# Products into an unread PSUM bank while TensorE waits, in a two-layer Fourier convolution

**Trace summary.** The page is one execution under the profiler, slowest core; times in us unless marked ns, Lnnn a source line. Parts: engine busy times, 40 slices in busy tenths (PEclk is TensorE's granted clock), DMA queues, the critical chain, the costliest instruction groups (busy, mean ns, idle before and its releaser), DMA issues. The chain is left out here.

```text
span 344.7 us, 8155 instructions; the slowest of 8 cores (333.9 to 344.7 us)
## 1 busy us (share of the span) xinstructions
PE 276.4 (80%) x3260; PEld 171.2 (50%) x3260; DVE 227.4 (66%) x761; ACT 166.0 (48%) x290; POOL 91.0 (26%) x95
## 2 busy tenths in 40 slices
PE   0566867781986679999999999987696787999991
PEld 0112511261443378988787877833343534545450
DVE  0068929974612374248789499989785965995941
ACT  1021412144223185678785655563454755676552
POOL 0000000001300011878678887890010300000000
PEclk9998989898799875999999999996899568888888
DMA  7997999999999993669796875367086144878777
GB/s 201 301 317 250 280 330 326 351 342 334 315 334 326 330 340 139 196 168 366 222 348 209 286 273 198 114 204 290 1 243 260 33 118 130 318 323 330 286 323 291
DMA packets 14522, 89.18 MB, mean 259 GB/s; under 512 B 1908, under 2 KB 2516, under 8 KB 6868
## 3 DMA queue, kind: packets, MB, share of 16 engines
q1 hardware_dynamic: 14484, 88.65, 75.9%
HBM read 68.20 MB, written 18.87 MB: 253 GB/s over the span
## 5 line engine op out<-in xcount | busy, mean ns | idle before, releaser
L1146 POOL TENSOR_TENSOR tiles<-tiles,act_out 128x512 f32<-128x512 f32 x64 | 80.4, 1272 | 25.0 <-ACT act_out L1107 24.5
L1034 PE MATMUL Rp<-Wskip,xts 128*128 128x128 f32 x512 | 71.9, 285 | 1.8 <-PEq L603 1.8
L1034 PEld LDWEIGHTS Rp<-Wskip,xts 128*128 128x128 f32 x512 | 69.3, 200 | 5.8 <-issue 1.9
L227 DVE BATCH_NORM_STATS2 bst<-tiles 128x6 f32<-128x64 f32 (+1 forms) x352 | 57.3, 245 | 7.2 <-POOL tiles L1146 7.2
L227 DVE BATCH_NORM_STATS2 rows<-tiles 128x6 f32<-128x256 f32 x128 | 42.3, 415 | 27.2 <-DMA tiles<-in_x 27.2
L180 PE MATMUL Yp<-tiles,tab 128*64 128x512 f32 x128 | 37.0, 731 | 24.6 <-DMA Rt<-in_tab_r 12.7
L1107 ACT ACTIVATE act_out<-Rp,itau 128x512 f32<-128x512 f32 x64 | 43.7, 685 | 20.8 <-PE Rp L1046 19.8
L1297 PE MATMUL Rp<-tiles,Wskip 32*64 32x512 f32 x448 | 36.1, 762 | 1.8 <-DVE S L1385 1.8
L180 PEld LDWEIGHTS Yp<-tiles,tab 128*64 128x64 f32 x128 | 10.3, 166 | 49.7 <-issue 19.5
L595 DVE STREAM_TRANSPOSE tiles<-tiles 128x512 f32<-128x512 f32 x56 | 34.6, 677 | 0.0
L464 ACT ACTIVATE xts<-Yp 128x512 f32<-128x512 f32 x16 | 9.6, 598 | 50.8 <-PE Yp L180 50.8
(11 more groups left out here) (170 smaller groups left out, 315.4 us busy)
## 6 DMA issues: line engine op xcount, KB each, us to landing
tiles<-in_x SPq DMA_DIRECT2D x11, 2048.0 KB, 18.9
xts<-in_xt SPq DMA_DIRECT2D x32, 512.0 KB, 5.1
tiles<-in_fw SPq DMA_DIRECT2D x4, 2048.0 KB, 18.4
out<-rows SPq DMA_DIRECT2D x8, 1024.0 KB, 5.6
out<-S_high SPq DMA_DIRECT2D x8, 1024.0 KB, 4.8
more_weights_ahead<-in_fw SPq DMA_DIRECT2D x3, 2048.0 KB, 32.8
S<-in_conv SPq DMA_DIRECT2D x6, 1024.0 KB, 7.0
xts<-in_fw SPq DMA_DIRECT2D x1, 2048.0 KB, 14.5
```

Of the source, the lines that this page charges most:

```text
L227: return nc.vector.bn_stats(bst[:, st, g, :], tiles.rearrange("p t b (w c) -> p (t b w) c", c=C)[:, :, 2 * g:2 * g + 2])
L1034: last = nc.tensor.matmul(Rp[ch % BR][:, P * i:P * i + P], xts[:, u % XT, P * wp:P * wp + P], Wskip[:, :], start=i == 0, stop=False)
L1146: nc.gpsimd.tensor_tensor(chunk(ch), chunk(ch), act_out[:, ch % AO, :], ALU.add).then_inc(x1_ready, 1)
```

**Starting point.**

| what | value |
|---|---|
| median of 3 runs | 343.91 us (342.42 to 344.08) |
| the profiled execution | 346.52 us, span of its slowest core 344.7 us |
| spans of the 8 cores | 333.9 to 344.7 us |
| mean granted TensorE clock of the 8 cores | 0.888 to 0.912 |
| PE busy | 276.4 us (80%) |
| DVE busy | 227.4 us (66%) |
| ACT busy | 166.0 us (48%) |
| POOL busy | 91.0 us (26%) |

**Computes.**

```python
def _L0_conv_ref(X, W_res, b_res, fw0, fw1):          # X (8, 256, 256, 64)
    res = X @ W_res + b_res
    X_ft = jnp.fft.rfft2(Xc, s=(r, r), norm='ortho')          # Xc: X as n, c, h, w
    top = jnp.einsum('bixy,ioxy->boxy', X_ft[:, :, :modes, :modes], w0)      # modes = 16
    bot = jnp.einsum('bixy,ioxy->boxy', X_ft[:, :, r - modes:, :modes], w1)
    ...
    Xo = jnp.fft.irfft2(out_ft, s=(r, r), norm='ortho')
    return jax.nn.silu(Xo + res)

def _L1_conv_ref(x, conv, skip_kernel, skip_bias):
    x_ft = jnp.fft.rfftn(x, axes=(-3, -2))
    out_trunc = jnp.einsum('bxyi,xyio->bxyo', x_ft[..., :16, :16, :], w)
    ...
    spectral = jnp.fft.irfftn(out_ft, s=spatial, axes=(-3, -2))
    return spectral + x @ skip_kernel + skip_bias

def _gn(v, G=32, eps=1e-5):           # mean and variance over height, width and 2 channels
    ...

x = x + _L0_conv_ref(_gn(x), L0_conv_W_res, L0_conv_b_res, L0_conv_fw0, L0_conv_fw1)
x = x + _L1_conv_ref(_gn(x), L1_conv_conv, L1_conv_skip_kernel, L1_conv_skip_bias)
```

**Patch.** A helper `keep_busy(bank, count)` puts `count` products of `D16` with itself (up to 128 columns of it as weights, all 256 as the moving operand) into a PSUM bank that nothing reads. It is called at these places of TensorE's program: in mixing 0 behind the joins of parts 4, 5 and 6 (6, 8 and 16 products) and behind the product for the scale (8); in layer 0 ahead of the last tile's transform (12), behind the means of the norm (4), ahead of its shift (6) and behind it (4); in mixing 1 at its end (6); and in layer 1 ahead of the first seven S products (10, then 2 each). The first of layer 0's places has a new wait, so that the bank is no longer read by ScalarE. Nothing else is changed.

```diff
--- before.py
+++ after.py
@@ -182,6 +182,11 @@
                         tile[:, hb].rearrange("p (w c) -> p w c", c=C)[:, wide * j:wide * j + wide, cp * t:cp * t + cp],
                         start=hb == 0, stop=hb == HB - 1)
             return last
+
+        def keep_busy(bank, count):
+
+            for _ in range(count):
+                nc.tensor.matmul(bank[:, 0:W], D16[:, 0:bank.shape[0]], D16[:, 0:W], start=True, stop=True)
 
         def turn(bank, Ysb, g):
 
@@ -632,6 +637,8 @@
                 JOIN = {0: Jp[0][0:2 * R2, 0:4 * C], 4: Jp[0][2 * R2:, 0:4 * C], 8: Jp[1][0:2 * R2, 0:4 * C],
                         12: Mp[0:2 * R2, 4 * C:]}
 
+                unread = (Jp[2][2 * R2:, 0:W], Op[0][:, 0:W])[layer]
+                BUSY_AFTER = ({4: 6, 5: 8, 6: 16}, {})[layer]
                 first_rows = [Jp[2][0:2 * R2, C * i:C * i + C] for i in range(2)]
 
                 SINES = M - layer
@@ -868,6 +875,7 @@
                             join_rows(8, 4).then_inc(joined_rows, 1)
                         elif layer == 0 and b == 7:
                             join_rows(12, 2)
+                        keep_busy(unread, BUSY_AFTER.get(b, 0))
                     if layer == 0:
                         join_rows(14, 2).then_inc(joined_rows, 1)
                     else:
@@ -875,8 +883,11 @@
                         join_rows(8, 4).then_inc(joined_rows, 1)
                     pe.wait_ge(dv, at["norms"])
                     nc.tensor.matmul(Np, ones[:, :], norm[:, :], start=True, stop=True).then_inc(pe_s, 1)
+                    if layer == 0:
+                        keep_busy(unread, 8)
                     if layer == 1:
                         join_rows(12, 4).then_inc(joined_rows, 1)
+                        keep_busy(unread, 6)
 
                 @block.sync
                 def _(sp):
@@ -968,6 +979,7 @@
                 due(NCH + HOFF + 5, ("w",))
                 due(NCH + HOFF + 6, ("x",))
                 Zbank, Nbank = Sp
+                unread = Rp[(NCH - BR) % BR]
 
 
                 BN_AT = {SCH * (st + 1) + 4 + i: (st, (0, HB), st, 4 * i, 4 * i + 4) for st in range(3) for i in range(SCH)}
@@ -1071,6 +1083,9 @@
                                 pe.wait_ge(f_free, m)
                                 dft_w(Zbank, Yt, 0, 4, (1,), (1, 0))
                             if kind == "h":
+                                if misc[m][1] == MSTEPS - 1:
+                                    pe.wait_ge(out_act, NCH - BR + 1)
+                                    keep_busy(unread, 12)
                                 wait_x1(pe, misc[m][1])
                                 last = dft_h(tiles[:, SLOT0[misc[m][1]]], bank, 0, 4, (1,))
                             else:
@@ -1091,9 +1106,12 @@
 
                                 pe.wait_ge(link, JOINED)
                                 norm_means_by_pe(pe, Nbank, norm_sems[1])
-
+                                keep_busy(unread, 4)
+
+                    keep_busy(unread, 6)
                     pe.wait_ge(skip_in, SKIP_LOADS)
                     norm_shift_by_pe(pe, Nbank, norm_sems[1])
+                    keep_busy(unread, 4)
 
                 @block.scalar
                 def _(act):
@@ -1312,6 +1330,8 @@
                         return last
 
                     for n in range(PASSES):
+                        if n < PASSES - 1:
+                            keep_busy(Rp[PASSES - 1], 2 if n else 10)
                         pe.wait_ge(low, SB * n // 16 + 1)
                         pe.wait_ge(third, SB * n // 16 + 1)
                         s_products(n).then_inc(s_ready, 1)
```

**Outcome.** New time over old: 1.0125, so slower.

| kernel | median us | runs (us) |
|---|---|---|
| before, beside the changed kernel | 343.17 | 342.11 to 344.08 |
| changed | 347.44 | 347.16 to 347.6 |

The ratio of the times is 1.0125, with a 95% interval of 1.0088 to 1.0162.

The account below looks back on a forecast made before the run. TensorE was taken to set the end, so time won ahead carries through. Gains of 1.6 + 0.8 + 0.8 + 1.4 + 0.2 = 4.8 us, less 0.5 us for late fillers, gave 339.6 us, range 336.5 to 342.8.

Parts of the forecast that it names:

- Mixing 0, minus 1.6 us: Last part of mixing 0: if the clock holds, its 32 products take 1.92 us instead of 3.57, minus 1.6 us.
- on the path: Mixing 0's last part: its 1.6 us was claimed to carry through to the kernel's end.
- Head of layer 0, minus 0.8 us: Fillers behind mixing 0's last part may hold the clock into layer 0's skip products (1.91 us at 0.50): 0.8 us counted.
- Norm chain and mixing 1, minus 0.8 us: Behind layer 0 nothing won; mixing 1's first products, 3.21 us at low clock against 1.92, partly hidden by VectorE: minus 0.8 us.
- VectorE leads the norm chain: Behind layer 0: VectorE leads, as TensorE waits for its shift, so nothing is won there.
- the strongest way to a slower kernel: Stretches stay too idle, clock falls, fillers at 0.50 take twice as long ahead of real products: about 345.5 us; slower 0.05.
- Head of layer 1, minus 1.6 us: Start of layer 1: faster skip products, minus 1.4 us for the first and 0.2 us for the second.
- the first skip product at minus 1.4 us: Layer 1's head: the first skip product lasted 3.72 us against 2.30 later, so minus 1.4 us.
- the second at minus 0.2: Layer 1's head: no filler stands ahead of the second skip product, so only 0.2 us gain counted.

**Why the prediction was wrong.**

The prediction was 339.6 us and faster, with four gains from a higher clock: 1.6 us in mixing 0, 0.8 us in the head of layer 0, 0.8 us in mixing 1 and 1.6 us in the head of layer 1. The kernel took 347.44 us against 343.17 us.

**The main cause is one that the sum left out: the added instructions move the places where TensorE waits for its own code.** In the head of layer 1 TensorE runs hundreds of products of 96x64 in about 10 ns each, and stands still at fixed numbers of its instruction stream, 256 apart. Each of the 126 standstills of over 0.5 us there, in eight kernels, ended 1.14 to 1.61 us after a packet of 16,384 bytes of code had landed. With 92 products put at the start of the program and none in any wait, so that later code moves as in the changed kernel, the kernel took 350.45 us against 345.04 us, 1.3% more, and 2.15 to 2.88 us of standstill appeared on all eight cores at the product where the changed kernel has 1.68 to 2.33 us on seven. With 128 such products, which are 256 instructions, the kernel took 345.63 us against 344.91 us, and that standstill was gone. The head of layer 1 took 21.5 us before the change, 23.0 us with it, 24.8 us with the 92 products and 21.3 us with the 128. (The kernel with the 92 also began its first mixing 2.2 us later in its traced execution, which the changed kernel doesn't, so not all of its loss stands for that of the change.)

The Trainium skill's page "Runtime: NRT & Kernel Launch", section "Instruction fetch mechanics", states that code is refilled in 16 KiB blocks of 256 instructions, and that crossing a boundary is mostly hidden. The traces agree with the 256 and with the 16,384 bytes of a packet. They don't agree with the hiding here: in the head of layer 1 a crossing costs up to 2.33 us in the changed kernel and up to 4.19 us when 102 products were added at its start, and the measurement decides.

**Mixing 0, minus 1.6 us: the clock held, the time didn't move.** The last part's 32 products did go from 3.57 to 1.92 us on the core that I had read. Two things took the gain away. Only three of the eight cores had the slow part before (3.33 to 3.61 us, the others 1.92). And the stage ends when the table for the next transform has landed: the SyncE queue's waits of the changed kernel, core 4, show it.

```profile
SPq L608 <- DMA Rt<-in_tab_r: 11.8, 1, 11.8
```

The same wait was 11.8 us before, on core 1, and on every core of both kernels the first product of layer 0 started 0.44 or 0.45 us after this table had landed. From the last part's start to the first product of layer 0 the mean of the cores went from 7.5 to 7.4 us. I had taken the part's wait for "on the path" from TensorE's row alone, and hadn't asked what ends the stage.

**Head of layer 0, minus 0.8 us: 0.3 us.** The clock still fell: on the slowest core of the changed kernel the granted clock was 0.50 from 120.4 to 134.0 us. From the first skip product to the first chunk every kernel here took 12.5 us, with fillers or without; I take that for the pace of ScalarE and VectorE. The first four chunks took 5.4 us instead of 5.7 (means of the cores).

**Norm chain and mixing 1, minus 0.8 us: 0.1 us, and a loss on some cores.** That VectorE leads the norm chain was right. But a fixed number of fillers lasts longer when the clock falls under them. The six ahead of the norm's shift took 0.83 us on five cores of the changed kernel and 1.39 to 1.46 us on the other three. On two of these the shift began 1.24 us after its operand was ready, instead of 0.15 us as on every core before the change. On core 6 the operand was ready at 241.16 us and the shift began at 242.41 us:

```profile
241.00 0.16 DVE L339 TENSOR_TENSOR mr<-mc,r 128x1 f32<-128x1 f32 x1
241.02 1.46 PE L189 MATMUL Rp<-D 96*128 96x256 f16 x6
...
242.41 0.37 PE L359 MATMUL Sp<-Wd,mr 64*1 64x64 f32 x2
...
242.88 0.21 DVE L341 TENSOR_TENSOR beta<-bd,Sp 1x64 f32<-1x64 f32 x1 [1.72 <-PE Sp L359]
```

The prediction had named fillers at a clock of 0.50 ahead of real products as the strongest way to a slower kernel. It is real, but it is the smaller part: the stage from the last chunk to the first product of mixing 1 grew by 0.4 us in the mean of the cores (17.9 to 18.3 us). Even that isn't all the fillers': with 128 products at the start and none in this stage it took 18.3 us as well, as two of the cores were 1.8 us late there. The first 32 products of mixing 1 took 3.49 us on the slowest core, where I had read 3.21 us before the change: the clock was still low. Mixing 1 itself, from its first to its last mode product, went from 12.0 to 11.9 us.

**Head of layer 1, minus 1.6 us: it came out at plus 1.6 us.** I had priced the first skip product at minus 1.4 us and the second at minus 0.2. In the mean of the eight cores the first went from 3.5 to 2.9 us, half of what I had counted, and the second from 2.2 to 3.0 us, the other way. With the code edges in the same place, the head's fillers did make the head shorter by 1.5 us (24.5 to 23.0 us beside the other fillers, 24.8 to 23.3 us without them). That this is near the 1.6 us of the sum is luck, as its parts were other ones. What a faster first skip product won was not passed on, as TensorE reached the end of its code and stood still. On most cores the clock then fell again: on core 7 the second skip product took 3.08 us instead of 1.98.

```profile
272.00:276.00 4.00, 3.98 (x182) 1.99 (x169) 3.10 (x7) 2.07 (x5) 0.00 (x0) 1.00 0.46 96
276.00:279.00 3.00, 0.70 (x27) 0.65 (x28) 1.88 (x3) 1.51 (x3) 0.00 (x0) 1.00 0.67 139
279.00:282.00 3.00, 2.92 (x45) 1.61 (x49) 2.67 (x5) 2.61 (x5) 0.00 (x0) 0.50 0.02 5
```

These are stretches of the changed kernel on core 7: us, length, busy time of TensorE's products, weight loads, VectorE, ScalarE and GpSimd, granted clock, DMA share and GB/s. TensorE is busy for 0.70 us of the 3 us in the middle, and has half its clock (1.2 GHz) in the stretch behind it.

**What stays open.** The changed kernel lost 4.3 us by the medians. On the four cores with full clock in layer 1 in both traces, the mean span grew by 2.8 us, 2.1 of them in the head of layer 1. Over all executions on record, of the kernel before on other chips, the mean core went from 339.1 to 340.3 us and the slowest, which sets the time, from 343 to 345.6 us. In the traced execution of the changed kernel the slowest core is the one without the 2 us standstill. Its head took 24.2 us, with the second skip product in 3.64 us at a clock of 0.50, so its loss there isn't explained by that standstill. The rest of the difference isn't traced to one place: mixing 1 waits for weights from DMA for differing times, from 9.7 to 14.2 us from its first to its last mode product on the cores of the changed kernel. Whether the fillers in the waits, with the code kept in place, gain anything in the whole time isn't decided either: the kernels with all of them, with part of them and with none, but with the edges in the same place, took 1.25%, 1.09% (those of layer 1's head alone), 1.70% (all but those) and 1.31% more than before, and the intervals overlap. The mean of the eight cores' spans points to a gain. Over the recorded executions it was 339.1 us before, 343.7 us with the 92 products at the start alone and 340.3 us in the changed kernel. But those are three and four executions on different chips, and the slowest cores differ by only 2.0 us (347.6 and 345.6 us).

**What to carry to other kernels.**

Adding instructions to an engine that runs long rows of short products is a change to its code's layout, and can cost more than the instructions' work: number the engine's records, look for idle stretches ended by "issue" at a fixed distance, and test a change against the same number of instructions put where nobody waits, and against a whole number of pieces (here 256 instructions). A stage that ends in a meeting of all engines is only made shorter by a faster engine if that engine is the last; here a table's DMA was. And a row of one core is no price for all eight: look at the same stage on every core first.

**What the runs showed of the hardware.**

- In the head of layer 1 TensorE stood still for 0.5 to 4.19 us at records 256 apart of its stream, at the same numbers in eight kernels, where the products ahead of the edge were short. At most of the other edges, where longer products or waits lay ahead, no stop is seen.
- All 126 of these stops ended 1.14 to 1.61 us after the landing of a 16,384-byte packet of code, and such packets started at least 3.26 us apart.
- With code edges in the same place, the standstill behind the first skip product was as long as 2.88 us with no filler, 3.02 us with all but those of the head, 3.15 us with those of the head alone and 2.33 us with all of them. Behind a piece of short products that ran in 1.7 to 1.8 us it was at most 1.41 us in the kernel before, where the next packet of code had started earlier than the piece's end, and up to 4.19 us where it started later.
- Of the seven cores of the changed kernel that stood still for 1.68 to 2.33 us, five ran the next skip product in 3.1 to 3.5 us instead of 1.98, with the granted clock fallen to 0.50 (core 7); the two with the shortest and the second shortest stop did not.
